# Turning quantised weight pieces by crossbar DMA from ScalarE's queue instead of by TensorE

**Profile.** How to read it: one execution, slowest core, us unless ns; L and a number is a source line. 1 busy time by engine, 2 the same in 40 slices (tenths; PEclk the granted TensorE clock), 3 DMA queues, 4 the chain that set the end, 5 groups by cost and what they waited for, 6 DMA issues and landing times.

```text
span 649.4 us, 10505 instructions; the slowest of 8 cores (630.3 to 649.4 us)
## 1 busy us (share of the span) xinstructions
PE 469.6 (72%) x3178; PEld 389.9 (60%) x3178; DVE 487.0 (75%) x738; ACT 192.0 (30%) x367; POOL 333.4 (51%) x379
## 2 busy tenths in 40 slices
PE   0034752997999999977973867787747972598878
PEld 0034641876788889966862655666536852487755
DVE  5976856999778788866878799789759767468751
ACT  0825230253254444430321223333310320122210
POOL 3746474767755555533796376657753971000000
PEclk9977895998788888866895889999987986599989
DMA  6300000465633343322551265556514500000001
GB/s 174 137 0 1 3 2 1 138 190 192 195 130 131 134 145 145 136 92 90 204 194 65 66 221 181 182 210 188 170 62 117 188 0 1 1 3 1 2 9 57
DMA packets 20790, 67.44 MB, mean 104 GB/s; under 512 B 3072, under 2 KB 4352, under 8 KB 20736
## 3 DMA queue, kind: packets, MB, share of 16 engines
q1 hardware_dynamic: 20736, 66.78, 31.0%
HBM read 65.72 MB, written 1.05 MB: 103 GB/s over the span
## 4 chain that ended last, share of the span: by engine, by line
PE 33%; DVE 29%; DVEq 12%; issue 10%; POOL 8%; DMA 4%; ACT 2%; SPq 0%; POOLq 0%; ACTq 0%
PE ps L1328 17%; DVE quant L232 8%; DVEq L706 8%; PE ps L1608 3%; DVE quant L236 3%; PE ps L1436 3%; DVE quant L713 2%; DVE mx_weights L457 2%; PE ps L1459 2%; DMA quant<-wd 2%; PE ps L1310 2%; POOL quant L591 1%; PE ps L1447 1%; DVE ln_t L891 1%; DVE quant L999 1%
## 5 line engine op out<-in xcount | busy, mean ns | idle before, releaser
L1328 PE MATMUL ps<-yT_t,ring 128*128 128x257 f32 x544 | 144.7, 427 | 31.4 <-DVE yT_t L909 31.4
L1328 PEld LDWEIGHTS ps<-yT_t,ring 128*128 128x128 f32 x544 | 115.1, 217 | 51.3 <-issue 32.5
L223 POOL TENSOR_SCALAR quant<-quant 128x32 int32<-128x32 int32 (+1 forms) x67 | 68.2, 1019 | 128.5 <-DVE quant L218 127.5
L591 POOL TENSOR_TENSOR quant<-quant 128x1024 f32<-128x1024 f32 (+1 forms) x67 | 123.9, 1849 | 10.0 <-POOL quant L227 0.2
L232 DVE TENSOR_SCALAR quant<-quant 128x1024 fp8e4<-128x1024 f32 (+3 forms) x81 | 92.7, 1145 | 12.9 <-POOL quant L591 11.7
L713 DVE TENSOR_TENSOR quant<-quant 128x1024 bf16<-128x1024 fp8e4 (+1 forms) x67 | 80.7, 1204 | 2.9 <-PE ps L1310 2.3
L236 DVE TENSOR_REDUCE quant<-quant 128x32 f32<-128x1024 f32 (+1 forms) x67 | 78.5, 1171 | 4.7 <-DMA quant<-wd 4.4
L1310 PE MATMUL ps<-identb_t,quant 128*128 128x128 bf16 (+1 forms) x520 | 44.1, 233 | 30.6 <-DVE quant L713 30.4
L1310 PEld LDWEIGHTS ps<-identb_t,quant 128*128 128x128 bf16 (+1 forms) x520 | 36.5, 105 | 44.3 <-issue 41.5
L1328 PE MATMUL ps<-pz,ring 128*128 128x257 f32 (+1 forms) x208 | 52.7, 400 | 4.0 <-DMA ring<-v 2.1
L1069 ACT ACTIVATE mx_weights<-ps 128x1024 bf16<-128x1024 bf16 x43 | 43.9, 1028 | 22.8 <-PE ps L1310 22.7
(11 more groups left out here) (230 smaller groups left out, 842.5 us busy)
## 6 DMA issues: line engine op xcount, KB each, us to landing
quant<-wgu SPq DMA_DIRECT2D x43, 512.0 KB, 4.4
quant<-wd SPq DMA_DIRECT2D x16, 512.0 KB, 4.6
ring<-v SPq DMA_DIRECT2D x12, 512.0 KB, 6.4
ring<-wv SPq DMA_DIRECT2D x8, 512.0 KB, 12.7
ring<-wq SPq DMA_DIRECT2D x8, 512.0 KB, 5.6
ring<-wk SPq DMA_DIRECT2D x8, 512.0 KB, 5.5
ring<-wo SPq DMA_DIRECT2D x8, 512.0 KB, 5.2
ring<-wl SPq DMA_DIRECT2D x8, 512.0 KB, 8.0
```

The lines of the kernel that those rows point to most:

```text
L223: return v.tensor_scalar(scale.bitcast(I32), amax.bitcast(I32), float(EXP_TINY), float(-(7 << 23)), ALU.max, ALU.add)
L591: pool.tensor_tensor(x, x, per_group(inverse), ALU.mult).then_inc(sem["q_scaled"], 1)
L1328: last = pe.matmul(unit_bank(kind, m)[0:rows_, 0:T], lhs(k), rhs(k), start=k == ks[0], stop=k == ks[-1])
```

**Old kernel.**

| | us |
|---|---|
| time, median of 3 runs | 650.39 (650.27 to 651.63) |
| the profiled execution | 650.93 |
| span of its slowest core, shown in the profile | 649.4 |
| TensorE busy | 469.6 (72%) |
| VectorE busy | 487.0 (75%) |
| ScalarE busy | 192.0 (30%) |
| GpSimd busy | 333.4 (51%) |
| chain that ended last: TensorE, VectorE, VectorE's sequencer, GpSimd | 33%, 29%, 12%, 8% |
| DMA, all from the sync engine's queue | 67.44 MB, 31.0% of 16 engines' span |

**Computes.**

```python
def mx_qdq(x, s_bits=3, e_bits=4, group=32):
    ...
    amax = jnp.max(jnp.abs(xg), axis=-1, keepdims=True)
    shared_exp = jnp.floor(jnp.log2(jnp.maximum(amax, tiny))) - bias
    scale = jnp.exp2(shared_exp)
    ...
    q = jnp.clip(q, -maxval, maxval)
    dq = (q * scale).reshape(shp)
    return x + jax.lax.stop_gradient(dq - x)

def mx_linear(x, w):
    return jnp.einsum('bsh,oh->bso', mx_qdq(x), mx_qdq(w))

h = _L0_tok_ref(...)                        # S4D
h = jnp.concatenate([cls, h], axis=1)
h = h + _L0_attn_ref(_layernorm(h), ...)    # attention, 32 heads
h = h + _L0_ffn_ref(_layernorm(h), ...)     # low-rank gate/up, silu, down, rank 256
h = h + _L1_attn_ref(_layernorm(h), ...)    # one linear layer
g, u = mx_linear(x, w_gate), mx_linear(x, w_up)      # x = _layernorm(h)
h = h + mx_linear(silu(g) * u, w_down)
```

**Modification.** The transposes on TensorE and the copies on ScalarE go, with their two semaphores and the PSUM banks' bookkeeping. In their place ScalarE's instruction stream issues one transposing DMA for each piece, SBUF to SBUF, straight to the weights' place. It is issued at the point whose VectorE step finishes the piece. VectorE, before it overwrites a buffer of dequantised rows, waits for the landing of the piece two before. Pieces of 704 columns are turned as six whole blocks. The loads stay in the sync engine's queue.

```diff
+    turned = [mem.sem(f"turned{n}") for n in range(2)]
...
+    def turned_piece(p):
+        return turned[p % 2], 16 * (p // 2 + 1)
+
+    def turn_piece(queue, p):
+        w, f, m = piece_of(p)
+        blocks = (w + P - 1) // P
+        queue.wait_ge(sem["q_done"], p + 1)
+        dst = wgu[:, m] if f is None else wd[:, f:f + blocks, P * m:P * m + P]
+        queue.dma_start_transpose(dst, dq[:, p % 2, 0:P * blocks]).then_inc(turned[p % 2], 16)
...
@@ VectorE, steps
-                        v.wait_ge(sem["q_turned"], old - 1)
+                        v.wait_ge(*turned_piece(old - 2))
...
@@ ScalarE
-        def keep(p):
-            w, f, m = piece_of(p)
-            bank = ps[:, turn_bank(p)].bitcast(BF16).rearrange("p (k m) -> p k m", k=KD)
-            a.wait_ge(sem["q_turned"], p + 1)
-            if f is None:
-                last = a.activation(wgu[:, m], bank, ACT.Copy)
...
         def turns(*point):
-            for p in turns_at(*point):
-                keep(p)
+            for p in steps_at(*point):
+                if p >= ROUND_LAG:
+                    turn_piece(a, p - ROUND_LAG)
...
@@ TensorE
-        def turn(p):
-            w = piece_of(p)[0]
-            pe.wait_ge(sem["q_done"], p + 1)
-            if turn_bank_free(p):
-                pe.wait_ge(sem["q_copied"], turn_bank_free(p))
-            bank = ps[:, turn_bank(p)].bitcast(BF16).rearrange("p (k m) -> p k m", k=KD)
-            for k in range((w + P - 1) // P):
-                n = min(P, w - P * k)
-                last = pe.transpose(bank[0:n, k], dq[:, p % 2, P * k:P * k + n], identb[:])
-            last.then_inc(sem["q_turned"], 1)
...
-            turns("v", m)
...
-                turns("att", g)
...
-            turns("ffn", f)
```

More of the change, by code:

```diff
@@ L148, in steps_at @@
     return range(*POINTS[point])
[L151 to L168, removed]
 def released_at(n):
@@ L392, in tower @@
              "s_exp", "t_ready", "t_done", "pv_ready", "pv_read", "o_done", "o_turned", "o_copied", "act_used",
-             "z_copied", "q_max", "q_scales", "q_scaled", "q_limited", "q_done", "q_turned", "q_copied", "v_ones",
+             "z_copied", "q_max", "q_scales", "q_scaled", "q_limited", "q_done", "v_ones",
              "y_turned", "y_quant", "yq_turned", "yq_copied", "m_cls", "c_turned", "c_read", "c_quant", "c_back",
@@ L443, in piece_source, with load_chunk @@
         return io["wgu"][m] if f is None else io["wd"][m][:, P * f:P * f + w]
+    def turned_piece(p):
[6 more added lines that the diff above has]
+        queue.dma_start_transpose(dst, dq[:, p % 2, 0:P * blocks]).then_inc(turned[p % 2], 16)
+    def load_chunk(queue, n):
+        name, m, width = PLAN[n]
+        if n >= RING:
+            queue.wait_ge(*chunk_used(n - RING))
+        queue.dma_start(slots[n % RING][:, 0:width], weights[name][m][:, 0:width]).then_inc(w_in[n % RING], 16)
     def cls_rows(n):
@@ L476, in _ @@
         sp.dma_start(cls[:], io["cls"]).then_inc(sem["consts_in"], 16)
[L478 to L483, removed]
         def piece(p):
@@ L493, in _ @@
         for n in range(RING):
-            chunk(n)
+            load_chunk(sp, n)
         n = RING
@@ L1005, in mx_quant @@
                 v.tensor_tensor(by_group(xq), by_group(x8), per_group(sc[0:rows_, 1, 0:n]), ALU.mult).then_inc(sem[done], 1)
-        v.wait_ge(sem["q_turned"], PIECES)
+        for p in (PIECES - 2, PIECES - 1):
+            v.wait_ge(*turned_piece(p))
         v.drain()
@@ L1148, in _ @@
                 square_chunk(c - 2)
-            turns("s4d", c)
         square_chunk(6)
@@ L1300, in _ @@
     def _(pe):
-        def turn(p):
-            w = piece_of(p)[0]
-            pe.wait_ge(sem["q_done"], p + 1)
-            if turn_bank_free(p):
-                pe.wait_ge(sem["q_copied"], turn_bank_free(p))
-            bank = ps[:, turn_bank(p)].bitcast(BF16).rearrange("p (k m) -> p k m", k=KD)
-            for k in range((w + P - 1) // P):
-                n = min(P, w - P * k)
-                last = pe.transpose(bank[0:n, k], dq[:, p % 2, P * k:P * k + n], identb[:])
-            last.then_inc(sem["q_turned"], 1)
-        def turns(*point):
-            for p in turns_at(*point):
-                turn(p)
         def product(kind, m, rows_, lhs, rhs, ks, norm=None):
@@ L1477, in _ @@
                 scores(g - 2)
-            if g < GROUPS:
-                turns("att", g)
             if 3 <= g < GROUPS + 3:
@@ L1491, in layer @@
                     column_means(n)
-                if kind in ("wo", "wl"):
-                    turns(kind, m)
         layer("wo", square_layer("wo", "wo", oT), 1)
         rank_unit = square_layer("u1", "u1", yT, 1)
-        turns("u1")
         for m in range(KR):
@@ L1531, in _ @@
         layer("v2", v2_block, 2)
-        turns("v2")
         layer("wl", square_layer("wl", "wl", yT, 2), 3)
-        turns("end")
         pe.wait_ge(*emptied(U["wl", KD - 1]))
@@ L1545, in _ @@
         pe.transpose(ps[0:KD, SUM, 0:P], yT[:, :, CLS], ident[:]).then_inc(sem["y_turned"], 1)
-        pe.wait_ge(sem["q_copied"], PIECES)
+        for p in (PIECES - 2, PIECES - 1):
+            pe.wait_ge(*turned_piece(p))
         for b in range(NB):
```

**After the run.** The kernel now needs 6.6% more time.

The changed kernel takes 694.08 us (median of 4 runs, 689.74 to 697.58) where the kernel before takes 650.65 us: 1.066 times as long, with a 95% interval of 1.058 to 1.074. The likeliest time forecast was 663 us, in a range of 641 to 694 us. Some executions of every variant show one half of the cores longer at a lower clock; they are counted here, and without them the medians of the changed variants move by at most 2.3 us and those of the kernel before by at most 4.6 us.

The account below looks back on a forecast made before the run. TensorE was taken to pace attention, and ScalarE's issue order to stall VectorE in the first feed-forward stage. 650.4 - 11 - 3 + 44 - 15 + 5 = 670 us; likeliest put a little below, 663 us, range 641 to 694 us.

Parts of the forecast that it names:

- two terms for the feed-forward stage: First layer's feed-forward: VectorE stalls add 44 us in all; less overlap of its limiting pass with GpSimd returns roughly 15 us.
- gain in attention: Attention: TensorE sets the pace, and a turned piece costs it 0.70 us; sixteen groups without it save 11 us.
- term for the shared DMA engines: DMA engines: transposing transfers that share them with 195 GB/s of loads may add 5 us.
- 3 us ahead of it: Between value products and attention: TensorE no longer waits for turning, an estimated saving of 3 us.
- issue + 0.48 + 0.1 us: First layer's feed-forward: VectorE idles this long per block, 2.1 us with an assumed 1.5 us issue, as SiLU starts later.
- About 15 us of it come back: First layer's feed-forward: with VectorE late, its limiting pass overlaps less with GpSimd, 1.38 us there against 0.68 us.
- the projections keep slack for the issue: First layer's projection and second layer's stages: ScalarE's slack holds the transfer's issue, so no time was added for it.

**Why the prediction was right in its direction and too low.**

The forecast was 663 us, from 641 to 694 us; the kernel took 694.1 us. Its two terms for the feed-forward stage held, its gain in attention showed only on cores with a lower clock, and there in part, and its term for the shared DMA engines was much too small.

The main cause of the measured outcome is a pair. The feed-forward stage of the first layer pays 27 us for ScalarE's order with a 1.25 us issue in it: ScalarE waits for VectorE's piece and issues its transfer before the SiLU that VectorE needs next. The two projections pay 6 and 11 us because loads and transposing transfers fill the 16 DMA engines together, so that transfers land late. With the feed-forward issue moved behind the next SiLU alone the kernel took 677.3 us; with most of the pieces' load bytes left out alone 681.5 us in one run; with both, and the issue also early in the projections, 652.3 us. The changed kernel takes 694.1 us and the one before 650.7 us. Neither half undone alone gives back more than 17 us of the 43. (The kernels with load bytes left out don't compute the reference's result.)

Point by point:

- *TensorE without the turns saves 11 us in attention (0.70 us in each of 16 groups), and 3 us ahead of it.* This step failed. It rested on TensorE setting attention's pace, read from the one core that the page shows, whose granted clock there was 0.80 where core 2's was 0.94. The windows view of core 5 before, core 2 before and core 2 after, in that order (duration; busy time and instructions of PE, PEld, DVE, ACT, POOL; TensorE clock; DMA share; GB/s):

```profile
175.00:285.00 110.00, 108.45 (x652) 97.33 (x650) 88.67 (x153) 47.46 (x112) 61.78 (x58) 0.80 0.38 140
```

```profile
175.00:285.00 110.00, 99.25 (x670) 88.61 (x668) 92.97 (x169) 50.05 (x123) 62.23 (x58) 0.94 0.39 141
```

```profile
175.00:285.00 110.00, 93.68 (x572) 82.99 (x570) 94.31 (x166) 36.72 (x109) 65.00 (x61) 0.95 0.68 185
```

  On core 2 TensorE had 11 us to spare in 110 before. Each of attention's 16 groups has a maximum on VectorE, and the starts of two such maxima stood 6.84 us apart (median); after, 6.83 us. So it was on six of the eight cores, before and after. Where the clock is low the step holds in part: the maxima stood 7.81 us apart on cores 4 and 5 before (clock 0.80), and 7.2 us on cores 0 and 1 after (0.78 and 0.80), 0.6 us less. But even there the stretch from the first norm to the output projection only went from 187 and 188 us to 183 and 184 us, 4 us in place of 14. The 3 us ahead of attention had no row to rest on and didn't show: from the first norm to the first maximum a core took 63.4 to 65.9 us before and 63.3 to 67.4 us after. From the start to the output projection the median core went from 286.3 to 291.0 us. The slowest core's time to there did fall, from 298.8 to 289.9 us, but the slowest core after had the high clock, so most of that is not the work saved.

- *VectorE idles for issue + 0.48 + 0.1 us at some 21 blocks, 44 us.* The mechanism is right, and the size by two errors that cancel. The issue was assumed at 1.5 us and takes 1.25 us; the steps from engine to engine were put at 0.1 us and take about 0.4 us (0.07, 0.15 and 0.17 us in one block). So a block's wait is 2.13 us where 2.08 was forecast. VectorE waited 47.8 us in 20 waits on the slowest core (39 to 52 us over the cores), of which some 4.5 us stood there before.

- *About 15 us of it come back, as the limiting pass overlaps less with GpSimd.* Right in size: in this stage that pass of VectorE took 27 to 32 us over the cores before, and 13.5 us after. The faster pass is measured, the overlap as its reason is argued. When the kernel before got the same wait without an issue, 17 us more of waiting on VectorE lengthened the stage by 3.6 us. With the DMA engines eased and the order kept, the feed-forward stage was 27 us longer than before, where these two terms say 44 - 15 = 29.

- *Transfers that share the engines with the loads add 5 us, and the projections keep slack for the issue.* This step failed too: the term was mis-sized. The two projections grew by 6.1 and 11.2 us, 17 us in place of 5, and in them VectorE waited 19 to 29 us for landings (23 to 39 us in all). With most load bytes left out they grew by 0 and 7 us. The feed-forward stage was still 15 us longer than before once its order was mended. The DMA share before, 0.55 to 0.60 in the stages that load most, was taken as leaving room, without a price for a transposed byte. After, 17.7% of 693.8 us over 67 pieces is 1.83 us of all 16 engines for a piece of 256 KB; 32.1% over 66.78 MB is 1.75 us for a load of 512 KB. A block of the feed-forward stage took about 4.2 us before and turns one piece: 1.83 / 4.2 is a share of 0.44, and with the loads' 0.60 that is 1.04, more than there is. These packets' times hold what they lost to the loads; with most load bytes left out a piece took 1.53 us, and the sum by that is 0.96. Either estimate leaves next to no room. On one core the share after was 0.91 in the values' projection and 1.02 in the output projection.

The costs don't add up as the prediction had them. In the feed-forward stage the order alone is worth 27 us (with most load bytes left out), the full engines alone 15 us (issue behind the next SiLU), both together 30 us: while ScalarE holds VectorE back, the transfers land in time. VectorE waits 0 to 4 us for landings in that stage with both, and 10 to 22 us with the order mended. That's why mending one of the two uncovers the other.

The Trainium skill's page "DMA: Bandwidth & Descriptors", section "Issuing engines are not separate DMA queues", says that DMAs from different issuing engines run on the same 16 DMA engines. The trace agrees, though the transposes have a queue of their own: their packets took 115 to 139 us of the 16 engines over the cores beside full loads and 101 to 109 us with most load bytes left out, for the same 17.05 MB; and the loads' packets took 194 to 210 us before and 217 to 227 us after, for the same 66.78 MB (without any transposes, in the kernel before with the wait added, two of eight cores reached 222 and 226 us as well, so the second pair alone would show little).

**What to carry to other kernels.**

Work that moves from an engine to DMA isn't gone: add its time on the DMA engines to that of the loads in each stage, and measure it for one piece first. An engine that issues a transfer waits for the data in its own program's order, so put the issue behind whatever the next step of another engine needs from it. And before a pacer is read from one core's rows, look at another core at a different clock: taking the turns off TensorE saved 0.6 us a group on the slowed cores, and nothing on the others.

**What the runs showed of the hardware.**

A transposing transfer of 128 x 1024 bf16 holds ScalarE's instruction stream for 1.25 us (1.23 us for six blocks; 4.7 us at the most on this core, in the second layer's projection just behind three weight loads), about as long as the copy of 1.02 us that it replaced. A plain load's issue took 0.33 us. This is the line of the transfers after, by instruction (min/median/max), and their landing:

```profile
L436 ACTq DMA_TRANSPOSE mx_weights<-quant x67: 1227/1249/4658, 122.9 to 576.0; - x67
...
DMA to landing us min/median/max: 2.8/4.6/16.0
```

A transposed byte took more than twice the DMA time of a loaded one, by the times of the packets: 17.05 MB in 122.8 us of all engines is 139 GB/s, where the loads made 300 GB/s beside them. The packets are small, 68,704 for 67 pieces, 248 bytes each. With most of the pieces' load bytes left out the rate was 166 GB/s (15.1% of 679.8 us). The Trainium skill's page "Advanced Engine Details and Errata", section "X-Bar Transpose (TRN2)", says that these transposes are as fast as regular DMAs and gives 350 to 400 GB/s; here, SBUF to SBUF beside loads, both rates measured are less than half of that, and the measurement decides for this case.
